# Bias blocks kept in DRAM for later sequences, and gaps turned half a step later, in a two-layer conditioned transformer

**Profiler page.** One profiled execution on the slowest core, in us unless ns is written; L12 is line 12 of the kernel. 1 busy time (PEld: TensorE's weight loads), 2 busy tenths in 40 slices (PEclk: granted clock), 3 DMA queues, 4 the chain that ended last, 5 costly groups with the idle time before them and its releaser, 6 DMA issues.

```text
span 1485.5 us, 18066 instructions
## 1 busy us (share of the span) xinstructions
PE 1230.8 (83%) x6552; PEld 684.1 (46%) x6552; DVE 797.7 (54%) x1547; ACT 596.8 (40%) x992; POOL 574.2 (39%) x590
## 2 busy tenths in 40 slices
PE   5488878897888787895999899989999898418996
PEld 3254555464555454551334523453246333306885
DVE  4464166317631754176647585667747772583330
ACT  2364246325623662153546245535544451002231
POOL 1484068207810970033545245334526342002232
PEclk9699999998999998996999899999999899658998
DMA  7400400130030003000002000200020004003452
GB/s 217 65 1 0 78 1 2 39 40 1 1 62 10 1 1 116 0 0 1 1 1 57 15 1 16 58 15 1 16 58 1 15 30 142 29 0 86 142 171 57
DMA packets 38712, 57.46 MB, mean 39 GB/s; under 512 B 3362, under 2 KB 33842, under 8 KB 37860
## 3 DMA queue, kind: packets, MB, share of 16 engines
q1 hardware_dynamic: 35380, 51.04, 13.4%
q0 software_dynamic: 3248, 5.32, 1.8%
HBM read 45.69 MB, written 10.65 MB: 38 GB/s over the span
## 4 chain that ended last, share of the span: by engine, by line
PE 57%; DVE 16%; POOL 13%; issue 8%; ACT 3%; DMA 1%; SPq 0%; DVEq 0%; ACTq 0%; POOLq 0%
POOL ring L466 8%; PE PS L537 6%; PE PS L515 5%; PE PS L836 4%; PE PS L883 4%; PE PS L1267 4%; PE PS L842 4%; PE PS L1249 4%; PE PS L348 3%; DVE negm L624 3%; PE PS L755 3%; POOL kl_stack L320 3%; PE PS L338 3%; DVE ssum L985 3%; PE PS L491 2%
## 5 line engine op out<-in xcount | busy, mean ns | idle before, releaser
L466 POOL TENSOR_SCALAR ring<-ring,rowmax 128x512 f32<-128x512 f32 x256 | 182.9, 726 | 166.7 <-DVE rowmax L435 166.6
L435 DVE CUSTOM_DVE_ANT_0 ring<-PS,kl_stack 128x512 f32<-128x512 f32 x256 | 164.4, 683 | 106.3 <-PE PS L328 104.6
L624 DVE TENSOR_REDUCE negm<-PS 128x2 f32<-128x1024 f32 x128 | 156.5, 1223 | 73.8 <-PE PS L491 73.8
L338 PE MATMUL PS<-ident,ring 128*128 128x128 f32 x1024 | 148.9, 291 | 50.4 <-POOL ring L466 48.4
L338 PEld LDWEIGHTS PS<-ident,ring 128*128 128x128 f32 x1024 | 115.3, 147 | 88.3 <-POOL ring L466 65.3
L675 POOL TENSOR_TENSOR kl_stack<-q_stack 128x1024 f32<-128x1024 f32 x32 | 75.3, 2354 | 150.5 <-ACT q_stack L600 105.2
L1030 POOL TENSOR_TENSOR ring<-w0buf,ring 128x512 f16<-128x512 f32 x64 | 73.8, 1154 | 141.1 <-ACT ring L972 140.6
L909 PE MATMUL PS<-wq1buf,hT 128*128 128x512 f32 x256 | 118.5, 593 | 0.0
L515 PE MATMUL PS<-ring 64*128 64x512 f16 x768 | 112.1, 400 | 0.0
L399 ACT ACTIVATE wq1buf<-PS 128x512 f32<-128x512 f32 x160 | 87.7, 597 | 57.1 <-PE PS L338 56.6
L675 POOL TENSOR_TENSOR kl_stack<-k_stack 128x1024 f32<-128x1024 f32 x32 | 75.5, 2364 | 69.4 <-DVE kl_stack L641 57.2
(11 more groups left out here) (186 smaller groups left out, 2385.5 us busy)
## 6 DMA issues: line engine op xcount, KB each, us to landing
q_stack<-inv_sums SPq DMA_DIRECT2D x6, 1024.0 KB, 9.6
qk_parts<-ring SPq DMA_DIRECT2D x8, 512.0 KB, 3.4
q_stack<-in_L_cond_fc1s SPq DMA_DIRECT2D x4, 1024.0 KB, 5.1
q_stack<-in_L_cond_fc2s SPq DMA_DIRECT2D x4, 1024.0 KB, 8.1
k_stack<-in_L_cond_fc1s SPq DMA_DIRECT2D x4, 1024.0 KB, 4.9
k_stack<-in_L_cond_fc2s SPq DMA_DIRECT2D x4, 1024.0 KB, 8.2
q_stack<-qk_parts SPq DMA_DIRECT2D x24, 128.0 KB, 5.2
k_stack<-qk_parts SPq DMA_DIRECT2D x24, 128.0 KB, 6.2
```

What stands on the lines that cost most here:

```text
L338: mm = nc.tensor.transpose(PS[:, 4 + kt % 2, q * P:(q + 1) * P], gap[n % 4][:, q, kt * P:(kt + 1) * P], ident[:, :])
L435: nc.vector.tensor_tensor_reduce(gap[n % 4][:, q, :], PS[:, AT0[n, q] % 4, :], bias_slot(b * H + n, q), 1.0, -3e38, ALU.add, ALU.max, rowm ...
L466: nc.gpsimd.tensor_scalar(gap[h % 4][:, q, :], gap[h % 4][:, q, :], -1.0, rowmax[:, h % 4, q:q + 1], ALU.mult, ALU.add).then_inc(a0["gap"], 1)
L624: nc.vector.tensor_reduce(negm[:, n % 2, :, q], PS[:, 4:6, :], AX.X, ALU.max, negate=True)\
```

**Starting point.**

| | before |
|---|---|
| time, median of 3 runs | 1486.41 us |
| time of the profiled execution | 1487.36 us |
| span of the profiled execution | 1485.5 us |
| mean granted TensorE clock over the span | 0.921 |
| PE busy | 1230.8 us, 83% |
| DVE (VectorE) busy | 797.7 us, 54% |
| ACT (ScalarE) busy | 596.8 us, 40% |
| POOL (GpSimd) busy | 574.2 us, 39% |
| first layer's attention, four stages, first group of transposes in the chain of waits at | 61.35, 204.05, 344.70, 487.34 us |

**Reference program.**

```python
def _L0_cond_ref(x, torus_dist, time_emb, mask, ...):          # x: (4, 512, 256), H = 16
    h = layer_norm(x, ln1_g, ln1_b) * (1.0 + scale[:, None, :]) + shift[:, None, :]
    qkv = (h @ Wqkv).reshape(B, L, 3, H, hd)
    ...
    scores = jnp.einsum('bhqd,bhkd->bhqk', q, k) / np.sqrt(hd).astype(np.float32)
    scores = scores - torus_dist[:, None, :, :] * torus_scale[None, :, None, None]
    attn = jax.nn.softmax(jnp.where(pad, NEG_INF, scores), axis=-1)
    out = jnp.einsum('bhqk,bhkd->bhqd', attn, v)
    ...
    x = x + out @ Wout
    x = x + (gelu(layer_norm(x) @ W1 + b1) @ W2 + b2)
    return x
```

**Modification.** TensorE's and ScalarE's lists take the transposes and exponentials of a head in other halves: blocks 0 and 1 of head n-2 move from the first half of step n to its second half, and blocks 2 and 3 to the first half of step n+1. The loop gets one more step at its end. In the first sequence the bias blocks q = 0 and 1 of each head are also stored to DRAM, and in the three later sequences these blocks are loaded from there by the SP queue; blocks 2 and 3 of the later sequences are shared out anew. Per four heads of a later sequence the computed bias blocks go from 6 to 3 on GpSimd, from 6 to 3 on ScalarE and from 4 to 2 on VectorE; 8 are loaded. In the first sequence all are computed as before.

```diff
+        bias_rows = nc.dram_tensor("bias_rows", (H, 2, P, L), fp32).ap()
...
+        def turned(n, half):
+            h = n - 3 + half
+            return [(h, kt) for kt in ((2, 3), (0, 1))[half] if 0 <= h < H]
...
         def bias_by(n, q):
-            return ("act", "pool", "dve", ("pool", "act")[n % 2])[q]
+            if n < H:
+                return ("act", "pool", "dve", ("pool", "act")[n % 2])[q]
+            return ("dma", "dma", ("dve", "act")[n % 2], ("pool", "pool", "act", "pool")[n % 4])[q]
+
+        def kept(m, q):
+            return a0[f"kept{m % 2}{q}"]
+
+        STORES = 16 * H // 2
...
         def bias_free(eng, m, q):
             if m >= 2:
                 eng.wait_ge(a0["max"], (m - 2) // H * UNITS + AT0[(m - 2) % H, q] + 1)
+                if m < H and q < 2:
+                    eng.wait_ge(kept(m, q), m // 2 * 16)
...
+        def keep_bias_sp():
+            for m in range(H):
+                for q in range(2):
+                    nc.sync.wait_ge(a0["bias_" + bias_by(m, q)], BIAS_AT[m, q])
+                    nc.sync.dma_start(bias_rows[m, q], bias_slot(m, q)).then_inc(kept(m, q), 16)
+
+        def load_bias_sp(m):
+            for q in range(2):
+                bias_free(nc.sync, m, q)
+                nc.sync.wait_ge(kept(m, q), STORES)
+                nc.sync.dma_start(bias_slot(m, q), bias_rows[m % H, q]).then_inc(kept(m, q), 16)
...
         # attn0_pe
-            for n in range(H + 2):
+            for n in range(H + 3):
...
-                    if n >= 2:
-                        turn_gap_pe(b, n - 2, 2 * half)
-                        turn_gap_pe(b, n - 2, 2 * half + 1)
+                    for u in turned(n, half):
+                        turn_gap_pe(b, *u)
...
-            for kt in range(QT):
+            for kt in range(2, QT):
                 weigh0_pe(b, GROUPS - 1, kt)
...
         # attn0_act
-            for n in range(H + 2):
-                todo = next_bias(b, n, "act")
-                for kt in range(QT):
-                    if n >= 2:
-                        exp0_act(b, n - 2, kt)
-                    if kt == 1 and n >= 7 and n % 4 == 3:
+            for n in range(H + 3):
+                todo = next_bias(b, n, "act") if n < H + 2 else []
+                for half in range(2):
+                    for u in turned(n, half):
+                        exp0_act(b, *u)
+                    if half == 0 and n >= 7 and n % 4 == 3:
                         raw0_act(b, n // 4 - 1)
-                    if kt % 2 == 1 and todo:
+                    if todo:
                         bias_act(*todo.pop(0))
...
         # attn0_dve, maximum
-                nc.vector.wait_ge(a0["bias_" + bias_by(b * H + n, q)], BIAS_AT[b * H + n, q])
+                m = b * H + n
+                if bias_by(m, q) == "dma":
+                    nc.vector.wait_ge(kept(m, q), STORES + 16 * ((m - H) // 2 + 1))
+                else:
+                    nc.vector.wait_ge(a0["bias_" + bias_by(m, q)], BIAS_AT[m, q])
...
         # SP queue
             for b in range(B):
                 stacks0_sp(b)
+                if b == 0:
+                    keep_bias_sp()
+                for n in range(2 if b > 0 else H, H + 2 if b + 1 < B else H):
+                    load_bias_sp(b * H + n)
```

More of the change, by code:

```diff
@@ L282, in cond_seq_kernel @@
                                           "qk", "v", "v_sbuf", "proj", "x_added", "hi", "lo", "stored", "consts",
-                                          "pen0", "pen1")}
+                                          "pen0", "pen1", "kept00", "kept01", "kept10", "kept11")}
         GROUPS = H // 4
```

**After the run.** New time over old: 0.9755, so faster.

The changed kernel takes 1450.92 us (median of 4 runs, 1445.70 to 1453.66) where the kernel before took 1486.30 beside it: ratio 0.9755, 95% interval 0.9726 to 0.9784. In a second batch it took 1448.85 us against 1486.39 (0.9734, 0.9713 to 0.9755). The profiled execution took 1451.15 us, its span is 1449.0 us.

The account below looks back on a forecast made before the run. TensorE's transposes waiting for the gaps, 48.4 us over four attention stages, were taken as the bound. About 6 us from the first sequence and 8 to 10 from each of three others gave 31 us, 1455 us, range 1443 to 1473.

Parts of the forecast that it names:

- TensorE waiting for the gaps: First layer's attention, four stages: transposes wait 48.4 us for the gaps, about 12 us in each stage.
- Half a step of slack: First layer's attention: turning half a step later gives GpSimd about 2 us more per head, against a 0.75 us mean wait.
- The lighter GpSimd: Later sequences' attention: GpSimd's work falls from 63.7 to about 55.5 us, against a 69 us stage, so it keeps up.
- About 6 us from the first sequence: First sequence's attention: GpSimd keeps its 63.7 us, a gap's slack is thin, so half of the 12 us wait goes.
- 8 to 10 us from each later sequence: First layer's attention in the three later sequences: each gains 8 to 10 us of the wait for the gaps.
- 31 us in all: Sum over the four attention stages: 31 us gained, the remaining wait going to exponentials and maxima; 1455 us.
- Stores and loads are off the path: Bias transfers: a slot is refilled two steps, some 9 us, before use; a transfer into the same stacks took 6.2 us.
- the way to a slower kernel: Loads landing later than two steps: VectorE waits 1 us in each of 48 heads, about 1503 us; slower had chance 0.08.

**Why the prediction was right.**

The main cause is the later place of the transposes in TensorE's list, half a step of the loop over the heads, and it is shown. With that half step alone, all bias blocks computed as before, the kernel took 1455.62 us: 30.8 of the 37.5 us that the whole change gave beside it. In that kernel TensorE's idle time before the transposes fell from 50.4 to 16.0 us. The forecast was 1455 us, a gain of 31; measured were 1450.92, a gain of 35.4. The mechanism was right and the sum somewhat small.

- **What binds: TensorE waiting for the gaps, 48.4 us over four stages.** Right. After the change the idle time before the transposes was 37.1 us less, and the four stages together were 36.7 us shorter. The Trainium skill, in "Perfetto Trace Analysis", section Optimization Strategy, says to look for the gaps on the engine that counts, find the semaphore behind each, and make that dependency start sooner or end faster. This case's trace agrees on where to look: the idle time found in this way shrank by as much as the four stages did. Making the dependency faster (fewer bias blocks on GpSimd, with the transposes in their old place) brought 13.6 us alone; giving TensorE other work in front of the wait brought the 30.8 us.
- **Half a step of slack, about 2 us for each head, is longer than the mean wait of 0.75 us.** Right, and right without help: with the half step alone four heads went from 18.78 us to between 16.7 and 17.4, GpSimd as loaded as before. In the second stage two such groups of four heads make 3.6 of its 7.6 us; the rest lies in the stage's start, before the first weighing of values, and in its end.
- **The lighter GpSimd is what lets it work in the later sequences.** The prediction had GpSimd keep up there because its work falls from 63.7 to 55.5 us. This step failed as a reason: with the half step alone the later stages were shorter by 7.6, 8.1 and 6.2 us, at 64.9 us of GpSimd work in the second. So the forecast for them came out near for another reason than the one given. The relief added 2.8, 2.3 and 1.7 us on top. It paid mostly at the start of a stage, where GpSimd makes gaps and bias blocks with no pause. This is the chain of waits there, in the kernel with the half step alone (L491 gaps, L330 bias blocks, L360 transposes):

```profile
194.49 0.67 POOL ring L491
195.16 0.67 POOL kl_stack L330
195.83 1.34 POOL ring L491 x2
197.17 0.83 POOL kl_stack L330
198.00 1.34 POOL ring L491 x2
199.35 0.67 POOL kl_stack L330
200.02 2.85 POOL ring L491 x4
...
207.74 0.68 POOL ring L491
208.42 0.04 issue
208.46 1.09 PE PS L360 x8
```

  The first weighing of values came 20.72 us after the first scores there (186.00 to 206.72), and 18.69 us in the changed kernel (185.32 to 204.01): 2.0 of the 2.8 us. Of these, 1.1 are TensorE's own busy time (17.30 against 16.19 us), at a granted clock of 0.75 against 0.82, and 0.9 idle time. Later in the stage four heads take 17.19 and 16.74 us with the half step alone, and 16.60 with both.
- **About 6 us from the first sequence, half of its 12 us of waiting, as GpSimd's slack is thin there.** Mis-sized: 8.05 us, with all its bias blocks computed. Half a step was enough slack for an engine that is busy 64.2 of 77.24 us.
- **8 to 10 us from each later sequence.** 10.4, 10.4 and 7.9: two a little over, one just under. Of the 2.5 us that the fourth gained less than the second, 1.5 lie in the end of the stage: from the last group's weighing to the projection it took 8.34 us, before 7.88, while in the second it fell from 7.17 to 6.16.
- **31 us in all, the rest of the 48.4 going to waits for exponentials and maxima.** Mis-sized: 17 us had been left for this rest. The transposes' wait for the gaps fell to 2.7 us, their waits for exponentials rose from 1.9 to 9.8 us, and the scores' waits for maxima from 5.8 to 7.0. That makes 36.6 us less waiting, about what the four stages lost (36.7).
- **Stores and loads are off the path.** Right: without any transfer the kernel took 1450.24 us and its four stages 303.75, against 303.45 with them. The trace shows no engine waiting for a load. A load of 256 KB landed in 2.7 us, 4.9 at the longest, not in the 6.2 that the prediction took from transfers of 128 KB into TensorE's operands, so the way to a slower kernel, loads later than two steps, was not taken.

The two parts of the change, the half step and the stored bias blocks, overlap: 30.8 and 13.6 us alone make 44.4, together they gave 37.5. Both shorten the same wait, and under it stands TensorE's own work, 68.17 of 74.30 us in the second stage.

**What to carry to other kernels.**

Where an engine that works through its list in order waits for a chain of others, first see whether its own independent work can stand between the start of the chain and the wait: here that move, with no work saved, gave most of what the whole change gave. Taking work off the engine in the middle of the chain paid little once the wait was covered, and what it paid came mostly in the fill of a stage, up to its first weighing of values, so look at the fill separately from the steady state. Two parts that attack one wait do not add up; time each alone before crediting either.

**What the runs showed of the hardware.**

The granted TensorE clock has a part in what the relief of GpSimd was worth. In the kernel with the half step alone, where TensorE stood idle between scores at the start of the second stage, the granted clock (a mean between the two levels, 1.2 and 2.4 GHz) was 0.62 and 0.87 in the first two stretches of 10 us and 1.00 from then on; in the changed kernel it was 0.66 and then 1.00. Eight transposes took 1.97 us at the lower level (at 193.04 and 195.48) and 1.09 us once the clock was full (at 208.46). TensorE's busy time in that stage was 69.66 us against 68.17, so about 1.5 of the 2.8 us between the two kernels go with the clock; over the four stages it was 280.11 against 276.94, 3.2 of 6.9 us. A slow start of a stage does not by itself bring this: the kernel before needed 24.06 us to its first weighing there, more than either, and still had a granted clock of 0.96 over the stage and 68.03 us of busy time. Why the lower level lasted longer with the half step alone was not shown.

Outside the four stages the profiled executions took 1142.5 to 1145.7 us (span less stages), and not in the order of the changes: 1145.35 before, 1145.55 changed, 1143.08 changed again. In the first changed profile two stretches of the second layer, whose code is the same, took 159.22 and 158.61 us at a granted clock of 0.96, where the kernel before took 157.63 and 156.87 at 0.97. In the second profile of the changed kernel they took 157.61 and 156.89 us at 0.97, so the longer time belongs to one execution and not to the change. The changed kernel's times go with the mean clock in the same way: 1443.49 us at 0.923, 1453.66 at 0.915. What makes an execution's clock higher or lower was not tried.
